# Two layer norms of a mixing part: which engine multiplies by the inverse root

### Which function is being tuned?

```python
def _layernorm(x, axis=-1, eps=1e-05):
    m = jnp.mean(x, axis=axis, keepdims=True)
    v = jnp.var(x, axis=axis, keepdims=True)
    return (x - m) / jnp.sqrt(v + eps)

def mixing(x, W_r, W_k, W_v, mu_r, mu_k):
    x_prev = jnp.concatenate([jnp.zeros((B, 1, C), x.dtype), x[:, :-1, :]], axis=1)
    xr = mu_r * x + (1.0 - mu_r) * x_prev
    xk = mu_k * x + (1.0 - mu_k) * x_prev
    r = jax.nn.sigmoid(jnp.einsum('btc,dc->btd', xr, W_r))
    k_act = jnp.square(jax.nn.relu(jnp.einsum('btc,dc->btd', xk, W_k)))
    return r * jnp.einsum('btc,dc->btd', k_act, W_v)

x = _layernorm(x + softmax_attention(x, ...))    # first norm; x is 2 x 1024 x 128
x = _layernorm(x + mixing(x, ...))               # second norm
x = _layernorm(x + sigmoid_attention(x, ...))
x = _layernorm(x + mixture_of_experts(x, ...))
```

### What was edited?

The four instructions that apply a norm are issued by GpSimd directly behind the six of its inverse root, for both norms of all four groups, and leave VectorE's program. Operands, shapes and the semaphores that announce the results stay. VectorE, which now waits for those results, waits once more for all groups of the second norm ahead of the sigmoid attention. The third and fourth norms stay on VectorE.

```diff
-def norm_apply(nc, dve, norm, g, y, out, ready):
+def norm_apply(eng, engine, norm, g, y, out, ready):
 
     std, moments = norm["inverse"][g % 2], norm["moments"][g % 2]
-    dve.wait_ge(norm["inverse_ready"], g + 1)
+    eng.wait_ge(norm["inverse_ready"], g + 1)
     for j in range(GB):
-        last = nc.vector.tensor_scalar(out[:, j, :], y[:, j, :], moments[:, j, 0:1], std[:, j:j + 1],
+        last = engine.tensor_scalar(out[:, j, :], y[:, j, :], moments[:, j, 0:1], std[:, j:j + 1],
                                        ALU.subtract, ALU.mult)
     last.then_inc(ready, 1)
...
+            def normalize1(g):
+                norm_root(nc, pool, norm1, g, minus_half)
+                norm_apply(pool, nc.gpsimd, norm1, g, y1[g % 2], x1[:, rows(g), :], x1_ready)
+
+            def normalize2(g):
+                norm_root(nc, pool, norm2, g, minus_half)
+                norm_apply(pool, nc.gpsimd, norm2, g, y2[g % 2], x2[:, rows(g), :], x2_ready)
+
...
-            norm_root(nc, pool, norm1, 0, minus_half)
+            normalize1(0)
             pool.wait_ge(small_loaded, 16 * 5)
             last_part["gpsimd"](pool)
-            norm_root(nc, pool, norm1, 1, minus_half)
-            norm_root(nc, pool, norm2, 0, minus_half)
-            norm_root(nc, pool, norm1, 2, minus_half)
-            norm_root(nc, pool, norm2, 1, minus_half)
-            norm_root(nc, pool, norm1, 3, minus_half)
-            norm_root(nc, pool, norm2, 2, minus_half)
-            norm_root(nc, pool, norm2, 3, minus_half)
+            normalize1(1)
+            normalize2(0)
+            normalize1(2)
+            normalize2(1)
+            normalize1(3)
+            normalize2(2)
+            normalize2(3)
...
             residual1(0)
-            apply1(0)
             mix(0)
             residual1(1)
             activate_key(0)
...
-            apply1(1)
             residual2(0)
             mix(1)
             residual1(2)
-            apply2(0)
             activate_key(1)
-            apply1(2)
             split_low(0)
             mix(2)
             residual2(1)
             residual1(3)
-            apply2(1)
             activate_key(2)
-            apply1(3)
             split_low(1)
             mix(3)
             residual2(2)
             activate_key(3)
-            apply2(2)
             residual2(3)
-            apply2(3)
             split_low(2)
             split_low(3)
...
             dve.wait_ge(values_zeroed, 2)
+            dve.wait_ge(x2_ready, GROUPS)
             for chunk in CHUNKS:
                 stacked(0, chunk)
```

More of the change, by code:

```diff
@@ L991, in residual1 @@
                 norm_statistics(nc, dve, norm1, g, y1[g % 2])
-            def apply1(g):
-                norm_apply(nc, dve, norm1, g, y1[g % 2], x1[:, rows(g), :], x1_ready)
             def mix(g):
@@ L1018, in residual2 @@
                 norm_statistics(nc, dve, norm2, g, y2[g % 2])
-            def apply2(g):
-                norm_apply(nc, dve, norm2, g, y2[g % 2], x2[:, rows(g), :], x2_ready)
             def split_low(g):
@@ L1109, in apply3 @@
             def apply3(g):
-                norm_apply(nc, dve, norm3, g, y3[:, rows(g), :], y3[:, rows(g), :], x3_ready)
+                norm_apply(dve, nc.vector, norm3, g, y3[:, rows(g), :], y3[:, rows(g), :], x3_ready)
             def split_experts():
@@ L1586, in apply3 @@
         def apply3(g):
-            norm_apply(nc, dve, norm3, g, y3[:, rows(g), :], x3[:, rows(g), :], x3_ready)
+            norm_apply(dve, nc.vector, norm3, g, y3[:, rows(g), :], x3[:, rows(g), :], x3_ready)
         def begin(g):
@@ L1614, in apply4 @@
         def apply4(g):
-            norm_apply(nc, dve, norm4, g, y[:, rows(g), :], final[:, rows(g), :], final_ready)
+            norm_apply(dve, nc.vector, norm4, g, y[:, rows(g), :], final[:, rows(g), :], final_ready)
         begin(0)
```

### What did one profiled run look like?

The page is one execution under the profiler, slowest core; times in us unless marked ns, Lnnn a source line. Parts: engine busy times, 40 slices in busy tenths (PEclk is TensorE's granted clock), DMA queues, the critical chain, the costliest instruction groups (busy, mean ns, idle before and its releaser), DMA issues. The chain is left out here.

```text
span 651.1 us, 12171 instructions
## 1 busy us (share of the span) xinstructions
PE 583.4 (90%) x4427; PEld 350.8 (54%) x4427; DVE 434.0 (67%) x1238; ACT 447.4 (69%) x797; POOL 136.4 (21%) x366
## 2 busy tenths in 40 slices
PE   5799999999999999999988786479999999888893
PEld 4565565655565566655545785333333333367773
DVE  3677766677766776677744286645565667696986
ACT  4677878788787877878855032269999999923331
POOL 0011111110111111111112142202343453330112
PEclk9899999999999999999989998669999999998998
DMA  5000000000000000000001202000000000000000
GB/s 197 1 2 1 0 2 2 2 2 1 1 2 1 1 1 1 2 2 1 2 2 68 91 1 68 0 2 1 1 2 2 1 1 2 3 1 1 17 18 32
DMA packets 4442, 8.66 MB, mean 13 GB/s; under 512 B 896, under 2 KB 2976, under 8 KB 4128
## 3 DMA queue, kind: packets, MB, share of 16 engines
q1 hardware_dynamic: 4384, 7.90, 3.5%
HBM read 6.85 MB, written 1.05 MB: 12 GB/s over the span
## 5 line engine op out<-in xcount | busy, mean ns | idle before, releaser
L298 ACT ACTIVATE a_e<-a_e,a_min 128x1024 f32<-128x1024 f32 (+7 forms) x256 | 195.4, 765 | 37.8 <-DVE a_min L356 37.0
L356 DVE CUSTOM_DVE_ANT_0 a_e<-psum,a_masks 128x1024 f32<-128x1024 f32 (+7 forms) x256 | 179.9, 754 | 40.9 <-PE psum L209 40.9
L224 PE MATMUL psum<-a_e,a_vs 128*64 128x512 f32 (+3 forms) x768 | 142.7, 499 | 5.0 <-POOL a_vs L421 4.2
L962 ACT ACTIVATE z_t<-psum 128x1024 f32<-128x1024 f32 x144 | 135.6, 1043 | 9.2 <-PE psum L831 8.2
L421 POOL TENSOR_TENSOR a_vs<-a_v,a_rec 128x128 f32<-128x128 f32 x128 | 52.1, 407 | 299.4 <-DVE a_rec L364 209.1
L224 PEld LDWEIGHTS psum<-a_e,a_vs 128*64 128x64 f32 x768 | 47.4, 136 | 80.5 <-issue 43.0
L889 PE MATMUL psum<-z_t,m_v 128*32 128x512 f32 (+3 forms) x832 | 78.2, 476 | 1.8 <-DVE z_t L1084 1.4
L209 PE MATMUL psum<-a_qh,a_kh 64*128 64x384 f32 (+3 forms) x384 | 74.3, 382 | 4.2 <-DVE a_min L356 4.2
L209 PE MATMUL psum<-a_qh,a_kl 64*128 64x384 f32 (+3 forms) x384 | 67.0, 342 | 0.0
L209 PE MATMUL psum<-a_ql,a_kh 64*128 64x384 f32 (+3 forms) x384 | 66.8, 342 | 0.0
L672 POOL COPY m_work<-m_work 32x64 f32<-32x64 f32 x120 | 41.0, 342 | 94.7 <-DVE m_work L1103 79.4
(11 more groups left out here) (173 smaller groups left out, 823.6 us busy)
## 6 DMA issues: line engine op xcount, KB each, us to landing
z_t<-in_x_t SPq DMA_DIRECT2D x2, 512.0 KB, 4.8
m_work<-in_x_rows SPq DMA_DIRECT2D x1, 1024.0 KB, 4.7
m_choice<-in_choices SPq DMA_DIRECT2D x1, 1024.0 KB, 6.8
z_t<-in_w SPq DMA_DIRECT2D x2, 512.0 KB
out<-z_t SPq DMA_DIRECT2D x4, 256.0 KB, 2.1
z_t<-in_w_kq SPq DMA_DIRECT2D x1, 896.0 KB, 8.2
z_t<-in_w_v SPq DMA_DIRECT2D x1, 512.0 KB, 5.3
wo<-in_w_o SPq DMA_DIRECT2D x1, 512.0 KB, 8.9
```

What stands on the lines that cost most here:

```text
L224: m = pe.matmul(z_acc[h * DH0:(h + 1) * DH0, c0:c1], v_scaled[i][:, h, :], e[h][i][:, c0:c1], start=(PLACE[i] == 0), stop=True, skip_group ...
L298: nc.scalar.activation(e[h][i][:, :], e[h][i][:, :], ACT.Exp, bias=row_min[:, h, i:i + 1], scale=-1.0, accum_out=row_sum[:, h, i:i + 1]).t ...
L356: nc.vector.tensor_tensor_reduce(e[h][i][:, :], scored(s, what, i, h), masks[:, T - w:T], 1.0, LARGEST, ALU.add, ALU.min, row_min[:, h, i: ...
L962: nc.scalar.activation(a[n % RING1][:, 2 * pair:2 * pair + 2, 0:width_of(t)], slot_of(s, t, pair), ACT.Sigmoid, scale=4.0 * DH1 ** -0.5).t ...
```

### How long did it take before?

| | |
|---|---|
| time, median of 3 runs | 654.36 us (652.73 to 655.0) |
| the profiled execution: time, span | 653.15 us, 651.1 us |
| busy in the span: PE, DVE, ACT, POOL | 583.4, 434.0, 447.4, 136.4 us |
| mixing part on the chain that ended last | 364.44 us (first VectorE instruction) to 424.88 us (first matmul behind it) |

### What was predicted before the run?

The prediction took the mixing part to be bound by latency, not by VectorE's load. Its terms summed to 1.5 us, plus some 0.3 us for overlaps: 654.36 + 1.8 = 656.2 us, between 654.5 and 659.5.

### Faster or slower?

Change in run time: +2.2%.

The changed kernel takes 668.94 us (median of four, 667.29 to 671.45) against 654.68 us of the kernel before in the same comparison: a ratio of 1.0222, with a 95% interval of 1.0175 to 1.0268. It is slower by 14.3 us, where 1.8 us were forecast.

What follows compares the result with a forecast made beforehand.

Steps and rivals of the forecast that it cites:

- the price of the moved instruction: Mixing part, GpSimd: four applies estimated at 1.3 to 1.6 us, likeliest 1.5, or 0.4 more than on VectorE.
- the bad case: Mixing part: much slower GpSimd instructions, at 600 ns each, would cost over 5 us, as each term grows.
- bound by latency: Mixing part: the chain of waits from statistics to mixing of one group sets the time, not VectorE's load.
- The forecast's other terms: Mixing part: 0.4 + 0.4 + 1.9 - 1.6 + 0.4 = 1.5 us, and some 0.3 us for overlaps.
- The fourth group's root: First norm of group 3: its root waits behind another norm's apply, 1.5 us, or 1.1 us at VectorE's pace.
- The last residual: End of mixing part: VectorE's last residual, no longer behind an apply, starts about 1.6 us earlier.
- The third group: First norm of group 2: its apply is hidden, since TensorE has other work until then; no cost.
- this case: Mixing part: GpSimd applies at VectorE's pace, 1.1 us; 1.1 us queueing against 1.6 us regained, about 653.5 us.
- the forecast's own sum: Mixing part: 0.4 + 0.4 + 1.9 - 1.6 + 0.4 = 1.5 us, before some 0.3 us for overlaps.
- the first two groups: First norm of groups 0 and 1: GpSimd's slower apply costs 0.4 us each on the path.
- the last apply: End of mixing part: the last apply, now on GpSimd, costs 0.4 us more.
- overlaps: Mixing part: VectorE's two-input additions overlap GpSimd's applies and one delays the other, some 0.3 us.

### Why was the prediction wrong?

**The cause.** The kernel lost 14.3 us because one apply of four blocks takes GpSimd 3.15 us where VectorE takes 1.1 us, and because it stands in the latency chain of the mixing part, mostly uncovered. With the same order of work, but with GpSimd applying the norms to only 58 columns of two of the four blocks, so that an apply took 1.17 us, the kernel ran as fast as before (ratio 1.0005, 0.9982 to 1.0028).

**The step that failed: the price of the moved instruction.** The forecast put four applies at 1.3 to 1.6 us, from a two-input operation of 407 ns and a cast of 336 ns of the same shape on GpSimd. The moved form, two operations with two scalars taken from each partition, takes 796 ns there, and four of them 3.15 us. Other forms, timed in one run, show what makes it up: 528 ns for one operation with a constant, 104 to 114 ns more for the second operation, 66 to 82 ns for each scalar taken per partition. The two-input subtraction took 396 ns in the same run. So the bounds were of other kinds of instruction, and both lay on the cheap side. The forecast named 600 ns an instruction as the bad case, with a cost of over 5 us; the real price lies beyond even that.

The Trainium skill, "GPSIMD Engine Reference", section "Engine selection", says that GpSimd is about twice as slow as VectorE in two-input operations and roughly at line rate in one-input ones. The trace of this kernel does not agree for this one-input form, 796 ns against 339 ns on VectorE, and the measurement decides.

**The steps that held.** That the mixing part is bound by latency held: VectorE was relieved of 8.5 us of work there, and the part became longer. The forecast's other terms came out about as said at the pace of VectorE, in the run with 1.17 us for an apply. The fourth group's root now queues behind another apply, and the stretch up to the end of that group's first apply took 7.68 us against 6.35 us before: 1.3 us, where 1.1 us were forecast. The last residual no longer waits behind an apply, and the stretch from there to the last root took 11.60 us against 13.00 us: 1.4 us came back, where 1.6 us were forecast. The third group stayed hidden (11.58 against 11.47 us), and the mixing part came to 60.89 us against 60.44 us. The forecast put this case at 653.5 us, just under 654.36 us; that run showed no difference (653.85 against 654.16 us).

Near the assumed price of 1.5 us the 1.6 us did not come back in full, though. With 20 columns of every block, at 1.68 us for an apply, it was 0.6 us (12.37 against 13.00 us): the residual waited for its matmuls, and the last eight of them took 1.67 us at a granted clock of 0.58, against 0.94 us at 1.00 in the run with 1.17 us.

**The terms that grew with the price.** With 3.15 us instead of 1.5 us the forecast's own sum is 2.0 + 2.0 us for the first two groups, 5.2 us for the fourth (the apply in front of its root, and its own), 1.6 us back at the last residual and 2.0 us for the last apply: 9.6 us, and 0.3 us for overlaps. The mixing part of the profiled execution lost 16.0 us. So the price alone does not fill the sum; two further steps did not hold at this price, and the overlaps were put too low:

- The third group, put at nothing, is no longer hidden: 4.0 us (15.43 us against 11.47 us from the end of the second group's first apply to ScalarE's copy of the third group). TensorE, which had covered its apply, waits for it at last, and 32 of its matmuls on the way take 5.5 us instead of 3.6 us at the lower clock.
- The 1.6 us that were to come back at the end vanish. The last residual's statistics are ready at 432.21 us, but GpSimd applies the norm before it until 433.90 us; VectorE's freed order only moved the wait into GpSimd's queue.
- The first apply of the second group meets VectorE's two large scalings and the two-input operations behind them and takes 4.53 us in place of 3.15 us; 2.7 us are lost up to its end instead of 2.0 us (13.21 against 10.52 us).

With the terms as they came out, 2.0, 2.7, 4.0 and 5.3 us for the four groups, 0.0 us at the last residual and 2.1 us for the last apply, 16.1 us together, the loss is accounted for.

### What carries over to other kernels?

Before an instruction is moved to another engine, find a row of that very form on it (operations, scalars from memory or constants, columns), and if there is none, time one or take a range wide enough for its absence; rows of another kind bound nothing. In a latency chain, work out the sum at both ends of the price: what is hidden at 1.5 us can lie open at 3 us, and a wait that is lifted on one engine comes back on the one that now does the work. An idle engine is a good home for work that others wait for only if it does it about as fast: here the move cost nothing at 1.17 us for an apply and 14.3 us at 3.15 us.

### What did the runs show of the hardware that was not expected?

**A one-input instruction of GpSimd dearer than a two-input one.** At 128x128 in f32, tensor_scalar took 528 to 804 ns, by its operations and scalars, and tensor_tensor 396 ns. It is not the one input as such: a cast from f32 to bf16 of that shape took 336 ns in the kernel before. The two-scalar form took 430 ns for 20 columns, 588 ns for 64 and 796 ns for 128: about 3.4 ns a column, (796 - 430) / 108, which leaves an estimated 360 ns that do not shrink.

**VectorE holds GpSimd up.** Timeline of the changed kernel, where the first apply of the second group is disturbed:

```profile
383.81 0.68 DVE L1045 TENSOR_SCALAR m_choose<-m_choice 128x1024 fp32r<-128x1024 f32 x1
383.87 4.53 POOL L483 TENSOR_SCALAR m_work<-m_work,m_norm_moments,m_norm_inverse 128x128 f32<-128x128 f32 x4
...
384.42 0.75 DVE L1045 TENSOR_SCALAR m_choose<-m_choice,m_cols 128x1024 fp32r<-128x1024 f32 x1
...
385.54 0.69 DVE L1019 TENSOR_TENSOR m_work<-psum,m_work 128x512 f32<-128x512 f32 x1 [0.37 <-PE psum L774]
386.27 0.69 DVE L1021 TENSOR_TENSOR m_work<-m_work 128x512 f32<-128x512 f32 x1
```

The four take 4.53 us, one after the other 1808, 792, 1177 and 790 ns: the first lies beside the two scalings, the second for the most part beside an operation that reads one of its inputs from PSUM (L1019), and the third starts beside one that reads both from SBUF (L1021). The two scalings pass in 0.68 and 0.75 us, as before. The Trainium skill, "SBUF — State Buffer", section "Who interferes with whom", says that the two engines share a pair of ports, which one instruction holds until its end, and that tensor_scalar on VectorE can be of the kind that takes it; the trace agrees for the instruction beside the scalings, which took 1.0 us longer than usual.

**TensorE's clock was lower behind the longer wait.** TensorE waits for GpSimd's apply of the second group before it goes on to 32 projections of the third; from the timeline of the changed kernel:

```profile
388.55 1.09 PE L758 MATMUL psum<-e_consts,m_work 128*128 128x128 f32 x4 [3.44 <-POOL m_work L483]
```

Windows over these 32 projections (length, then busy time and instructions of each engine, granted clock, DMA share, GB/s), first before, then after:

```profile
382.80:386.60 3.80, 3.80 (x35) 3.80 (x34) 3.27 (x12) 1.94 (x3) 1.56 (x2) 1.00 0.00 0
```

```profile
389.40:395.20 5.80, 5.80 (x35) 5.77 (x34) 1.53 (x2) 1.94 (x3) 4.97 (x9) 0.64 0.00 0
```

About the same matmuls take 5.80 us at a granted clock of 0.64, a mean of the levels of 1.2 and 2.4 GHz, against 3.80 us at 1.00. TensorE had waited 3.44 us for the apply, where before it had waited 1.40 us for VectorE's. The slower clock is 2 us of the 16 that the mixing part lost, a consequence of the dear apply: in the run that cut it to 1.17 us the 32 take 3.57 us on the chain that ended last, as before the change.
